# Polynomial attention with unscaled feature products, the basis change moved behind the sums over keys, and the query products cut into 32 by 32 tiles

### What is the reference?

```python
def _cheb_features(x, m):
    ts = [jnp.ones_like(x), x]
    for _ in range(m - 2):
        ts.append(2.0 * x * ts[-1] - ts[-2])
    return jnp.stack(ts[:m], axis=-1)
...
q, k, v = jnp.split(x @ w_in.T, 3, axis=-1)      # 16 heads of 16
q = jnp.clip(q * 0.25, -1.0, 1.0)
k = jnp.clip(k * 0.25, -1.0, 1.0)
tq = _cheb_features(q, 11)
tk = _cheb_features(k, 11)
tq = tq * beta[None, :, None, None, :]
kv = jnp.einsum('bhskm,bhsv->bhkmv', tk, v)
out = jnp.einsum('bhsdm,bhdmv->bhsv', tq, kv)
return out.transpose(0, 2, 1, 3).reshape(B, S, 256) @ w_out.T
```

### What was edited?

The features are no longer Chebyshev polynomials but cheaper polynomials that span the same space: one ScalarE step for an even order, one VectorE step for an odd one. A matrix T turns them into Chebyshev polynomials; T transposed times beta times T, 36 numbers for even and 25 for odd pairs of orders, is worked out on GpSimd and VectorE from a table (`mixing`) and applied to the turned sums over keys in `assemble`. `assemble(0)` moves from chunk 2 to chunk 4 and `assemble(1)` from chunk 4 to chunk 6. The block matrices shrink from 128 x 128 to 32 columns; the products with them are cut into 32 x 32 tiles, the second half row one column tile further than the first, which a rolled copy of `w_out` undoes. The orders are used in another order, and `sum_kv` and `times_kv` wait for the new counts.

```diff
+SQUARES = (2, 4, 8, 6, 10)
+PRODUCTS = (3, 5, 7, 9)
+USE_ORDER = (0, 1, 2, 3, 4, 5, 8, 7, 6, 9, 10)
...
-    kv = a.take(2 * B * M * P).rearrange("p (o b m c) -> p o b m c", o=2, b=B, m=M)
-    turned_kv = a.take(M * 32).rearrange("p (m c) -> p m c", m=M)
+    kv = a.take(2 * B * M * 32).rearrange("p (o b m c) -> p o b m c", o=2, b=B, m=M)
+    turned_kv = a.take(4 * M * 32).rearrange("p (n m c) -> p n m c", n=4, m=M)
+    mixed_kv = a.take(M * 32).rearrange("p (m c) -> p m c", m=M)
+    table = a.take(MIX * M)
+    weighted = a.take(2 * MIX * M).rearrange("p (o x m) -> p o x m", o=2, x=MIX)
+    mix = a.take(2 * MIX).rearrange("p (o x) -> p o x", o=2)
+    terms = a.take(len(EVENS) ** 2 * 32)
...
+            for o in range(2):
+                nc.gpsimd.tensor_tensor(weighted[:, o, :, :], table.rearrange("p (x m) -> p x m", x=MIX),
+                                        mem.beta[:, o, None, :].broadcast_to([P, MIX, M]),
+                                        ALU.mult).then_inc(table_weighted, 1)
...
-            def even(c, m):
-                n = 5 * c + m // 2
+            def square(c, m):
                 if m == 2:
                     act.wait_ge(clipped, pieces(c))
                 elif m in (4, 8):
-                    act.wait_ge(even_ready, 5 * c + m // 4)
+                    act.wait_ge(even_ready, squares(c, m // 2))
                 else:
-                    act.wait_ge(odd_ready, 4 * c + m // 4)
-                nc.scalar.activation(order(c, m), order(c, m // 2), ACT.Square).then_inc(squared, 1)
-                act.wait_ge(squared, n)
-                nc.scalar.activation(order(c, m), order(c, m), ACT.Identity, scale=2.0,
-                                     bias=mem.const[:, K_MINUS:K_MINUS + 1]).then_inc(even_ready, 1)
+                    act.wait_ge(odd_ready, products(c, m // 2))
+                half = order(c, m // 2)
+                if m in (4, 8):
+                    ins = nc.scalar.activation(order(c, m), half, ACT.Square, scale=2.0,
+                                               bias=mem.const[:, K_MINUS:K_MINUS + 1])
+                else:
+                    ins = nc.scalar.activation(order(c, m), half, ACT.Square, scale=1.0 if m == 2 else 4.0)
+                ins.then_inc(even_ready, 1)
...
-            def odd(c, m):
-                n = 4 * c + m // 2
-                lo = m // 2
+            def product(c, m):
+                even, other = {3: (2, 1), 5: (4, 1), 7: (4, 3), 9: (8, 1)}[m]
                 if m == 3:
                     dve.wait_ge(clipped, pieces(c))
-                if m in (3, 7):
-                    dve.wait_ge(even_ready, 5 * c + (m + 1) // 4)
-                if m > 3:
-                    dve.wait_ge(odd_ready, 4 * c + (m + 1) // 4 if m < 9 else 4 * c + 2)
-                nc.vector.tensor_tensor(order(c, m), order(c, lo), order(c, lo + 1), ALU.mult).then_inc(product, 1)
-                dve.wait_ge(product, n)
-                nc.vector.scalar_tensor_tensor(order(c, m), order(c, m), 2.0, order(c, 1), ALU.mult,
-                                               ALU.subtract).then_inc(odd_ready, 1)
+                if m == 7:
+                    dve.wait_ge(odd_ready, products(c, 3))
+                else:
+                    dve.wait_ge(even_ready, squares(c, even))
+                nc.vector.scalar_tensor_tensor(order(c, m), order(c, even), -0.5, order(c, other), ALU.add,
+                                               ALU.mult).then_inc(odd_ready, 1)
+            def turn_sums(b):
+                dve.wait_ge(used, 2 * b + 2)
+                for o in range(2):
+                    nc.vector.transpose(turned_kv[:, 2 * b + o, :, :].rearrange("p m c -> p (m c)"),
+                                        mem.ps[:, SUMS + 2 * b + o, 0:M * 32]).then_inc(sums_turned, 1)
             def assemble(b):
-                dve.wait_ge(used, 2 * b + 2)
-                block = mem.const[:, K_BLOCK:K_BLOCK + P]
+                block = mem.const[:, K_BLOCK:K_BLOCK + 32]
+                dve.wait_ge(sums_turned, 2 * b + 2)
                 for o in range(2):
-                    link(nc.vector.transpose(turned_kv.rearrange("p m c -> p (m c)"),
-                                             mem.ps[:, SUMS + 2 * b + o, 0:M * 32]))
-                    link(nc.vector.tensor_tensor(turned_kv, turned_kv,
-                                                 mem.beta[:, o, :, None].broadcast_to([P, M, 32]), ALU.mult))
-                    nc.vector.tensor_tensor(
-                        kv[:, o, b, :, :].rearrange("p m (g c) -> p m g c", g=G32),
-                        turned_kv[:, :, None, :].broadcast_to([P, M, G32, 32]),
-                        block.rearrange("p (g c) -> p g c", g=G32)[:, None, :, :].broadcast_to([P, M, G32, 32]),
-                        ALU.mult).then_inc(kv_ready, 1)
+                    for first, n, x0 in ((0, len(EVENS), 0), (1, len(ODDS), len(EVENS) ** 2)):
+                        t = terms[:, 0:n * 32 * n].rearrange("p (y x c) -> p y x c", y=n, x=n)
+                        g = mix[:, o, x0:x0 + n * n].rearrange("p (y x) -> p y x", y=n)
+                        own = turned_kv[:, 2 * b + o, first:M:2, :]
+                        link(nc.vector.tensor_tensor(t, g[:, :, :, None].broadcast_to([P, n, n, 32]),
+                                                     own[:, None, :, :].broadcast_to([P, n, n, 32]), ALU.mult))
+                        link(nc.vector.tensor_reduce(mixed_kv[:, first:M:2, :], t.rearrange("p y x c -> p y c x"),
+                                                     AX.X, ALU.add))
+                    nc.vector.tensor_tensor(kv[:, o, b, :, :], mixed_kv, block[:, None, :].broadcast_to([P, M, 32]),
+                                            ALU.mult).then_inc(kv_ready, 1)
                     dve.wait_ge(kv_ready, 2 * b + o + 1)
             clip(0)
             for c in range(8):
-                odd(c, 3)
-                odd(c, 5)
+                product(c, 3)
+                product(c, 5)
                 if c == 0:
                     clip(1)
-                odd(c, 7)
-                if 1 <= c < 7:
+                product(c, 7)
+                if 1 <= c < 6:
                     clip(c + 1)
-                odd(c, 9)
-                if c in (2, 4):
-                    assemble(c // 2 - 1)
+                product(c, 9)
+                if c == 1:
+                    dve.wait_ge(table_weighted, 2)
+                    for o in range(2):
+                        link(nc.vector.tensor_reduce(mix[:, o, :], weighted[:, o, :, :], AX.X, ALU.add))
+                if c == 4:
+                    turn_sums(0)
+                    turn_sums(1)
+                    assemble(0)
+                if c == 6:
+                    assemble(1)
+                    clip(7)
...
             def times_kv(c):
                 o, b = c % 2, (c - 4) // 2
+                pe.wait_ge(kv_ready, 2 * b + o + 1)
                 if c < 6:
-                    pe.wait_ge(kv_ready, 2 * o + 2)
+                    pe.wait_ge(sums_turned, 2 * o + 2)
                 else:
-                    pe.wait_ge(kv_ready, 2 * b + o + 1)
                     pe.wait_ge(o_kept, 2 * (c - 6) + 2)
-                for m in range(M):
+                for m in USE_ORDER:
                     if m == 1:
                         pe.wait_ge(clipped, pieces(c))
-                    elif m and m % 2 == 0:
-                        pe.wait_ge(even_ready, 5 * c + m // 2)
+                    elif m in SQUARES:
+                        pe.wait_ge(even_ready, squares(c, m))
                     elif m:
-                        pe.wait_ge(odd_ready, 4 * c + m // 2)
+                        pe.wait_ge(odd_ready, products(c, m))
                     for h in range(2):
-                        ins = nc.tensor.matmul(mem.ps[:, 2 * o + h, :], kv[:, o, b, m, :],
-                                               order(c, m)[:, h * N:(h + 1) * N], start=(m == 0), stop=(m == M - 1))
+                        for g in range(G32):
+                            rows, j = slice(32 * g, 32 * g + 32), (g + h) % G32
+                            ins = nc.tensor.matmul(mem.ps[32 * j:32 * j + 32, 2 * o + h, :], kv[rows, o, b, m, :],
+                                                   order(c, m)[rows, h * N:(h + 1) * N], start=(m == USE_ORDER[0]),
+                                                   stop=(m == USE_ORDER[-1]))
                 ins.then_inc(used, 1)
...
+def mixing():
+    t = np.zeros((M, M))
+    t[0, 0] = t[1, 1] = 1
+    t[2], t[4], t[8] = ([2.0 * (j == m) - (j == 0) for j in range(M)] for m in (2, 4, 8))
+    for m, f in ((3, 4.0), (5, 4.0)):
+        t[m] = -t[m - 2]
+        t[m, m] += f
+    t[7] = -t[1] - t[3] - t[5]
+    t[7, 7] += 16.0
+    t[9] = -t[7]
+    t[9, 9] += 4.0
+    t[6] = -2 * t[4] - 3 * t[2] - 2 * t[0]
+    t[6, 6] += 2.0
+    t[10] = -t[6] - 2 * t[8] - 2 * t[2] - 2 * t[0]
+    t[10, 10] += 2.0
```

(60 more changed lines are left out.)

### What did one profiled run look like?

One profiled execution on the slowest core, in us unless ns is written; L12 is line 12 of the kernel. 1 busy time (PEld: TensorE's weight loads), 2 busy tenths in 40 slices (PEclk: granted clock), 3 DMA queues, 4 the chain that ended last, 5 costly groups with the idle time before them and its releaser, 6 DMA issues. The chain is left out here.

```text
span 1502.0 us, 18445 instructions
## 1 busy us (share of the span) xinstructions
PE 1289.3 (86%) x5444; PEld 637.4 (42%) x5445; DVE 736.0 (49%) x1345; ACT 577.4 (38%) x1076; POOL 259.3 (17%) x256
## 2 busy tenths in 40 slices
PE   0768999998999997699946879943999999999996
PEld 0431233232323253455523334521666666666664
DVE  6538777877887236256648796273111111111111
ACT  0330667676767742033313875010222222222221
POOL 7001100000000003713342000003222222222211
PEclk9985999999999998899977999966999999999998
DMA  3282830333030040222240000025111122111661
GB/s 101 73 201 105 192 44 3 44 44 45 3 43 2 1 152 15 105 71 81 83 154 9 1 0 1 22 90 191 19 29 22 22 60 74 22 23 27 227 232 14
DMA packets 53330, 99.40 MB, mean 66 GB/s; under 512 B 7918, under 2 KB 37806, under 8 KB 50960
## 3 DMA queue, kind: packets, MB, share of 16 engines
q1 hardware_dynamic: 41600, 77.24, 18.2%
q0 software_dynamic: 11664, 21.32, 6.2%
HBM read 68.26 MB, written 31.20 MB: 66 GB/s over the span
## 5 line engine op out<-in xcount | busy, mean ns | idle before, releaser
L534 DVE TENSOR_REDUCE NM<-banks 128x1 f32<-128x1024 f32 x256 | 301.2, 1218 | 83.1 <-PE banks L579 83.0
L512 ACT ACTIVATE arena<-banks 128x512 f32<-128x512 f32 x512 | 269.1, 601 | 113.1 <-PE banks L612 113.0
L1441 PE MATMUL banks<-arena 128*128 x624 | 276.1, 595 | 0.0
L1381 DVE TENSOR_TENSOR arena<-arena,banks 128x1024 f32<-128x1024 f32 x39 | 47.6, 1221 | 323.1 <-ACT arena L1329 323.1
L579 PE MATMUL banks<-arena 96*128 96x512 bf16 x512 | 173.1, 414 | 16.3 <-PEq L214 13.1
L1465 PE MATMUL banks<-arena 128*128 x780 | 182.3, 381 | 2.1 <-DVE arena L1396 0.8
L1441 PEld LDWEIGHTS banks<-arena 128*128 128x128 f32 x624 | 116.2, 191 | 131.9 <-issue 131.9
L612 PE MATMUL banks<-arena 99*128 99x512 bf16 x512 | 153.4, 386 | 11.1 <-DVE NM L534 9.2
L1465 PEld LDWEIGHTS banks<-arena 128*128 128x128 f32 x780 | 145.0, 190 | 39.3 <-issue 23.2
L621 PE MATMUL banks<-arena 128*32 128x512 f32 x1024 | 147.9, 612 | 0.0
L1329 ACT ACTIVATE arena<-banks 128x512 f32<-128x512 f32 x78 | 42.3, 595 | 245.2 <-PE banks L1441 245.2
(11 more groups left out here) (206 smaller groups left out, 1308.6 us busy)
## 6 DMA issues: line engine op xcount, KB each, us to landing
arena<-in_gu SPq DMA_DIRECT2D x8, 2048.0 KB, 8.5
arena<-qk_parts SPq DMA_DIRECT2D x96, 128.0 KB, 6.3
arena<-in_dn SPq DMA_DIRECT2D x8, 1024.0 KB, 11.0
qk_parts<-arena SPq DMA_DIRECT2D x16, 384.0 KB, 2.5
rows<-const SPq DMA_DIRECT2D x1, 5304.0 KB, 23.4
arena<-rows SPq DMA_DIRECT2D x39, 136.0 KB, 2.1
arena<-in_w SPq DMA_DIRECT2D x1, 4608.0 KB, 14.2
arena<-parts SPq DMA_DIRECT2D x8, 512.0 KB, 7.7
```

The lines of the kernel that those rows point to most:

```text
L512: nc.scalar.activation(mem.e[:, u % 4, j * N:(j + 1) * N], mem.ps[:, pair_of(unit_mod(s, qb, u)).start + j, :], ACT.Exp).then_inc(exp_done, 1)
L534: nc.vector.tensor_reduce(mem.NM[:, qb, mb:mb + 1], mem.ps[:, pair, :], AX.XY, ALU.max, negate=True).then_inc(ms_free, 1)
L1441: ins = nc.tensor.matmul(mem.ps[:, GU[0] + q, :], xgT[:, p, k, :], w[:, k, q * N:(q + 1) * N], start=(k == 0), stop=(k == KD - 1))
```

### How long did it take before?

| | |
|---|---|
| median of 3 runs | 1500.29 us (1499.65 to 1503.06) |
| the profiled execution | 1503.8 us, span 1502.0 us |
| PE / DVE / ACT / POOL busy over the span | 1289.3 / 736.0 / 577.4 / 259.3 us |
| TensorE's mean granted clock | 0.928 |
| 820 to 880 us: PE, DVE, ACT busy | 45.3, 51.4, 48.4 us |
| 880 to 960 us: PE, DVE, ACT busy | 80.0, 44.1, 40.0 us |

### Did it help?

The edit saved 2.6% of the run time.

| | before | after |
|---|---|---|
| median | 1499.97 us (4 runs) | 1462.2 us (4 runs, 1460.41 to 1462.72) |
| after over before | | 0.9743, 95% interval 0.9726 to 0.976 |
| span of the profiled execution | 1502.0 us | 1460.8 us |
| first projection of the stage to the end of the query products | 161.0 us | 119.6 us |

The spans differ by 41.2 us and the stage by 41.4 us, so between these two executions the whole gain is made there. The medians differ by less, 37.8 us, because the profiled execution of the kernel before was a long one (1503.8 us).

A forecast was written before the change was run, and what follows sets the result against it. ScalarE and VectorE were taken to bound the kernel up to the last sum over keys, TensorE after it. The stage's end was summed as 864 + 57 = 921 us against 965, minus 44; forecast 1461 us, between 1449 and 1494.

The forecast's parts named there:

- The forecast's own sum: First projection to end of query products: 864 us for the sums plus 57 us gives 921 against 965, minus 44 us.
- Eight tiles at once: Query products on TensorE: 32 by 32 tiles, eight running together, take 38 us in place of 75 for four chunks.
- The sums end 19 us sooner: Sums over keys: without rescalings and half of VectorE's steps they end at 864 us, 19 us earlier.
- TensorE then waits about 10 us: Behind the sums over keys: TensorE waits about 10 us while VectorE clips, turns four banks and mixes.
- From the sums to the end 57 us: Behind the sums: products at 38 us, VectorE's mixing and its waits, and 7 us of projections, about 57 us.
- If only four tiles overlapped: Query products keep their 75 us; 19 - 10 leaves 9 us of gain, 1491 us; one chance in four.
- the mixing of one half: VectorE behind the sums: some 1150 and 800 elements multiplied and reduced, about 5 us per half.

### Why was the prediction right?

The time was forecast at 1461 us and measured at 1462.2 us; the main cause of the gain of 37.8 us (0.9743, interval 0.9726 to 0.976) is that the query products are cut into 32 by 32 tiles, of which eight work at once. With the tiles alone put into the kernel before, it took 1457.57 us (0.9716 of before); with everything but the tiles it took 1498.92 us (0.9987, interval up to 1.0004). "The stage" below runs from the first projection of the polynomial attention to the end of its query products: 161.0 us before, 119.6 us after.

That the number came within 1.2 us is in part luck. The forecast's own sum lets the stage end at 921 us in place of 965, 44 us sooner; taken from the median of 1500.29 us that is 1456 us, and the forecast gave no reason for the 1461. In the profiled executions the stage gained 41.4 us, 2.6 less than the sum. The terms one by one:

- Eight tiles at once, 38 us in place of 75: measured. A chunk's products take 9.67 us at full clock, four 38.7, against 76.1 before. A record costs 55 ns against 431, which is 7.8 times less, and the records start in groups of eight every 429 ns, where before the change one started in that time. With both half rows on the same four tiles a chunk took 19.09 us and the kernel 1496.68 us, so the shift by one tile between them is worth half of the time. The Trainium skill, "TensorEngine Tiling (Array Packing)", section "Key Properties", states that different tiles load and multiply in parallel, and the trace agrees at eight. The Trainium skill states in the same page's section "Gotcha 1: PSUM Pressure" that different row tiles can't use one bank at the same time; here four diagonal tiles on four row groups wrote different partitions of one bank four at once (108 ns a record against 431, started in groups of four), so for this shape the measurement decides otherwise.
- The sums end 19 us sooner with the cheaper features, at 864 us: measured 865.28 us, 18.6 us sooner when counted from the stage's first projection.
- TensorE then waits about 10 us: measured 10.79 us, behind a clip, a product, four turns, the first half of the mixing and its mask.
- From the sums to the end 57 us: measured 59.8 us. The 57 were 10 of waiting, 38 of products and 7 of projections, which leaves 2 for waits on VectorE's further mixing. The 2 held: TensorE stopped once more, for 1.79 us, because VectorE mixed the second batch before it clipped the last chunk, ScalarE waited for the clip, and its copies came late; with the mixing left out that wait was gone. Of the 2.8 us that were missing, 0.8 lie in the first wait, 0.7 in products at full clock (38.7 against 38), and 1.3 in the clock, for which the sum had no term: after the wait the first chunk took 10.97 us, at a granted clock of 0.66 in its first 4 us, in place of 9.67. When the same kernel was run again, that chunk took 12.57 us.
- If only four tiles overlapped, a wait of 10 us against 19 saved was to leave 9 us of gain, 1491 us: this branch was put too large. With the new features but 128 by 128 products the stage gained 3.0 us, as the wait was 11.9 us and the first chunk took 22.02 us in place of 19.05 behind it at the half clock. With four tiles at once it gained 5.6 us, and the kernel took 1496.68 us.
- The features' share with the tiles in place was not forecast as a term of its own. By the stages (122.9 us with the tiles alone, 119.6 and 120.95 with the whole change) it is 2 to 3 us. The total says the opposite by 4 us (1457.57 us with the tiles alone against 1461.67 us for the whole change in its second set of runs; the two were not run in the same set, and the intervals of their ratios to the kernel before overlap). In the traces that difference lies outside the stage: the stage began 3 us sooner in the trace of the tiles alone than in that of the whole change's second set, and the 16 records of the experts' gate behind it ran at full clock in 1.92 us against 3.64. The gate's part need not come from the features, as it also took 1.92 us in the kernel with the new features and four tiles at once. For the earlier start no run shows a cause. Whether cheaper features and mixing are worth anything in the whole time stays open.

### What carries over to other kernels?

A block-diagonal product need not run as a full 128 by 128 one: cut it to its 32 by 32 blocks and put products that follow each other on different tiles, also when they belong to different outputs, and undo the shift in a later weight. Here that took a chunk's products from 19.0 us to 9.67. A cheaper stage that hands its cost to one step behind a barrier gains only the difference: here 17.8 us saved ahead of the sums came to 3.0 us, so count the new wait and the slow start behind it together. Look also at what stands behind a long job in an engine's own order: the mixing of the second batch ran beside TensorE's products and still cost it 1.8 us, because the last chunk's clip was queued behind it. When a sum and the product before it want opposite layouts, weigh both: moving the stride from one to the other moved 0.8 us for each 1152 elements with it.

### What did the runs show of the hardware?

- Reading with a long stride slowed VectorE by about 1.6 times: a sum over 1152 elements took 2.15 us when it read every 32nd word and 1.35 us when it read word after word, 1.87 and 1.17 ns an element. A multiplication of 1152 elements took 2.15 us, too, when one of its inputs was read at every 64th word in runs of 6, and 1.35 us with runs of 32 neighbours; there stride and length of the runs changed together. This was forecast too small: the mixing of one half was put at 5 us and took 6.5 with the mask. The Trainium skill, "SBUF — State Buffer", section "Specifications (TRN2)", states that SBUF has lines of 16 bytes, that full bandwidth needs at least two accesses in each, and that every crossing to a new line pays a penalty; the trace agrees in kind.
- A wait of 4.7 us was as costly to TensorE's clock as those of 10.8 us: without the mixing the clock was 0.50, the lower of its two levels (1.2 GHz), in the first 3.66 us behind the wait and the first chunk took 12.36 us, more than the 10.97 us behind the longer wait of the whole change. When the whole change was run again the same wait of 10.79 us was followed by 12.57 us, so over 9.67 us at full clock the loss was 1.3 us once and 2.9 us once for one and the same program.
- The clock's cost shows in the kernel before as well: behind its wait of 7.97 us the last 64 records of the sums took 6.63 us in place of 4.94, at 0.50 in their first 3 us. In the changed kernel that wait is gone and the last sums take 4.94 us; the loss stands behind the new wait instead.
